# One program for all stages of a two-layer transformer, and a rebuilt experts stage

### What is the reference?

```python
x = x + layernorm(attention(layernorm(x)))        # A: 32 heads of 8, 8 kv heads, rope, causal
x = x + layernorm(ternary_swiglu(layernorm(x)))   # B: 256 -> 704 -> 256
x = x + layernorm(rwkv(layernorm(x)))             # B: time mixing, then channel mixing 256 -> 1024 -> 256
x = x + layernorm(moe(layernorm(x)))              # C: 32 experts, top 6, 96 slots an expert, one shared expert

# moe, after the router: scores = sqrt(softplus(h @ gate.T)), top 6, weights normalized to 1.5
pos   = cumsum(onehot(eid)) - 1                   # slot of a token in its expert; valid if pos < 96
xb    = zeros((32, 97, 256)).at[eid, pos].set(h)  # rows of each expert
inter = silu(xb @ w_gate.T) * (xb @ w_up.T)       # 256 -> 128
yb    = inter @ w_down.T                          # 128 -> 256
y     = sum over the 6 choices of weight * yb[eid, pos]   + shared expert
```

### What does the change do?

- All seven iterations are issued into one block. Semaphores are no longer cleared; each is counted on from iteration to iteration (`Count`). Waits that the meetings stood for are written out.
- In an iteration with both attention and dense work, the products of maximum steps 0, 1 and 2 are issued ahead of the dense stage's transposes.
- The experts are unrolled. Four accumulator tables take the scatters of experts 0 to 23 in turn, tables 0 and 1 those of 24 to 31. Tables 2 and 3 are read back and summed first; the final sum adds that sum to tables 0 and 1.
- Weights have 20 slots instead of 8, and the first 20 experts' weights are loaded from the start of the last iteration with dense work.
- Rows, hidden values and the like move to other scratch tensors, and the weight vector of the slots gets semaphores of its own.
- Two more tables are emptied at the start (`NACC` is 4).

```diff
-NACC = 2
+NACC = 4
+EARLY = 24
+NSLOT = 20
...
+class Count:
+    def __init__(self, sem):
+        self.sem, self.base, self.sum = sem, 0, 0
+    def up(self, n=1):
+        self.sum += n
+        return self.sem, n
+    def to(self, n):
+        return self.sem, self.base + n
...
-        def load_experts(sp, done, p):
-            for q in range(AHEAD):
-                sp.dma_start(tiles["we"][:, q, :], a["we"][AHEAD * p + q]).then_inc(done[q], 16)
+        def load_experts(sp, group):
+            for e in range(4 * group, 4 * group + 4):
+                sp.dma_start(slots_of[e % NSLOT], a["we"][e]).then_inc(experts_in[group], 16)
...
-            with nc.Block() as block:
+            if True:
...
-                    if last:
-                        load_experts(sp, experts_in, 0)
+                    if delay:
+                        sp.wait_ge(*A_done.to(0))
+                        for group in range(NSLOT // 4):
+                            load_experts(sp, group)
...
                     def scores_for_max(s):
...
+                        if s == 0:
+                            pe.wait_ge(*ones_in.to(0))
+                            pe.wait_ge(*stack_in.to(0))
+                            pe.wait_ge(*A_vaug.to(0))
+                            pe.wait_ge(*A_done.to(0))
...
+                    if doA and doB:
+                        for s in range(FIRST):
+                            scores_for_max(s)
                     if doB:
                         transposed(F_T1, 0)
-                        pe.wait_ge(B_hT, 2)
+                        pe.wait_ge(*B_hT.to(2))
                     for s in range(STEPS):
-                        if doA:
+                        if doA and (s >= FIRST or not doB):
                             scores_for_max(s)
...
-            nc.multi_engine_barrier(mybir.ALL_ENGINES, sems_to_clear=range(sems[0].num, sems[-1].num + 1))
+            for count in sems:
+                count.base = count.sum
...
-        iteration(project=0)
...
+        with nc.Block() as block:
+            iteration(project=0)
...
+            iteration(doC=True, last=True)
...
+        def chain(e):
+            return e % NACC if e < EARLY else e % 2
+        def puts(c, before):
+            return sum(chain(e) == c for e in range(before))
...
+            for n, group in enumerate(ALL[2:]):
+                for e in group:
+                    sp.wait_ge(e_xt, e - AHEAD + 1)
+                    sp.wait_ge(e_idx, e - AHEAD + 1)
+                    load_rows(e)
+                for e in group:
+                    sp.wait_ge(e_ys, e + 1)
+                    load_weights(e)
+                if NSLOT // 4 + n < E // 4:
+                    sp.wait_ge(e_y, 4 * n + 4)
+                    load_experts(sp, NSLOT // 4 + n)
+            for c in (2, 3):
+                sp.wait_ge(e_put[c], 16 * puts(c, E))
+            for g in range(B):
+                for c in (2, 3):
+                    sp.dma_start(acc[c][g], d["acc"][c][g * T:(g + 1) * T]...).then_inc(c_early[g], 16)
...
+            for g in range(B):
+                dve.wait_ge(c_early[g], 32)
+                link(dve.tensor_tensor(acc[2][g], acc[2][g], acc[3][g], ALU.add))
             def sums(g):
-                dve.wait_ge(c_in[g], 16 * NACC)
-                total = acc[g][0]
-                link(dve.tensor_tensor(total, total, acc[g][1], ALU.add))
+                dve.wait_ge(c_in[g], 32)
+                total = acc[0][g]
+                link(dve.tensor_tensor(total, total, acc[1][g], ALU.add))
+                link(dve.tensor_tensor(total, total, acc[2][g], ALU.add))
...
             for e in range(E + NACC):
                 if e >= NACC:
                     n = e - NACC
-                    pool.wait_ge(e_put[n % NACC], 16 * (n // NACC + 1))
+                    pool.wait_ge(e_put[chain(n)], 16 * puts(chain(n), n + 1))
                     pool.sem_inc(ye_free, 1)
                 if e < E:
-                    q = e % AHEAD
+                    q, c = e % AHEAD, chain(e)
+                    if puts(c, e):
+                        pool.wait_ge(e_put[c], 16 * puts(c, e))
                     pool.wait_ge(e_idx, e + 1)
                     pool.wait_ge(e_ys, e + 1 + AHEAD)
                     pool.indirect_dma_start(
-                        out=d["acc"][e % NACC], out_offset=...
+                        out=d["acc"][c], out_offset=...
```

More of the change, by code:

```diff
@@ L235, in transformer @@
-        experts_in = [ctx.enter_context(nc.semaphore(f"experts_in{q}")) for q in range(AHEAD)]
-        def load_experts(sp, done, p):
-            for q in range(AHEAD):
-                sp.dma_start(tiles["we"][:, q, :], a["we"][AHEAD * p + q]).then_inc(done[q], 16)
+        qwords = flat(qst[:]).bitcast(F32)
+        kwords = kst[:].rearrange("p a b c -> p (a b c)").bitcast(F32)
+        rows, first, second, small = Scratch(flat(big[:])), Scratch(flat(pp[:])), Scratch(flat(aa[:])), Scratch(flat(bb[:]))
@@ new lines, in transformer @@
+        WE = [P, NC * 2 * EI + C]
+        homes = [Scratch(flat(probs[:])), Scratch(qwords), Scratch(kwords)]
+        slots_of = [homes[0 if n < 10 else 1 if n < 15 else 2].cut(WE) for n in range(NSLOT)]
+        sums = [Scratch(flat(probs[:])), Scratch(qwords), Scratch(kwords), Scratch(flat(r1[:]))]
+        BATCH = [P, NT, C]
+        low, high, mid, one = ([sums[k].cut(BATCH) for _ in range(n)] for k, n in ((0, 7), (1, 4), (2, 4), (3, 1)))
+        parts = {0: low[3:7], 1: high, 2: mid, 3: low[0:3] + one}
@@ new lines, in transformer @@
+        tiles = {
+            "xs": rows.cut([P, AHEAD, C + 1])[0:CAP],
+            "xT": rows.cut([P, AHEAD, NC * CAP]),
+            "the": first.cut([P, AHEAD, EI])[0:CAP],
+            "hid": second.cut([P, AHEAD, EI])[0:CAP],
+            "hidT": small.cut([P, AHEAD, CAP]),
+            "wt": small.cut([P, AHEAD])[0:CAP],
+            "idx": small.cut([P, AHEAD])[0:CAP].bitcast(U32),
+            "ye": Scratch(flat(wck[:])).cut([P, AHEAD, C])[0:CAP],
+            "x6": [z, hB, r2[:].rearrange("p k t -> p (k t)").rearrange("p (j c) -> p j c", c=C), hA],
+            "we": slots_of, "parts": parts, "norm": Scratch(flat(hBT[:])),
+        }
@@ L243, in transformer @@
+        experts_in = [ctx.enter_context(nc.semaphore(f"experts_in{n}")) for n in range(E // 4)]
+        def load_experts(sp, group):
+            for e in range(4 * group, 4 * group + 4):
+                sp.dma_start(slots_of[e % NSLOT], a["we"][e]).then_inc(experts_in[group], 16)
         N_LATER = 19 + 1 + NACC
@@ L426, in norm_stats @@
             at = slice(tiles[0], tiles[-1] + 1)
-            dve.tensor_scalar(ve[:, at], mv[:, at, 1], EPS, None, ALU.add).then_inc(var, 1)
+            dve.tensor_scalar(ve[:, at], mv[:, at, 1], EPS, None, ALU.add).then_inc(*var.up(1))
         def norm_apply(dve, out, src, mv, rs, tiles=range(NT)):
@@ L966, in _ @@
                         deviations(B_var, 9 if doB else 1, B_rs, veB, rsB)
-                    if doC:
-                        pool.wait_ge(C_put, 16 * NT * TOPK)
-                        pool.dma_reset(range(C_put.num, C_put.num + 1))
+                    if last:
+                        pool.wait_ge(*C_put.to(16 * NT * TOPK))
                 @block.vector
@@ new lines, in rotate_queries @@
+                        dve.wait_ge(*A_mm.to(3))
+                        dve.tensor_tensor(r1[:], psum[:, 2:4, :], cos, ALU.mult).then_inc(*A_qk.up(1))
+                        dve.wait_ge(*A_mm.to(4))
+                        dve.tensor_tensor(r2[:], psum[:, 0:2, :], sin, ALU.mult).then_inc(*A_qk.up(1))
+                        dve.wait_ge(*A_qk.to(2))
+                        dve.tensor_tensor(r1[:], r1[:], r2[:], ALU.add).then_inc(*A_rest.up(1))
+                    def rotate_keys():
+                        dve.wait_ge(*A_mm.to(5))
+                        dve.tensor_tensor(kr1, psum[0:WQK, 4, :], rope[0:WQK, 0, :], ALU.mult).then_inc(*A_qk.up(1))
+                        dve.wait_ge(*A_mm.to(6))
+                        dve.tensor_tensor(kr2, psum[0:WQK, 5, :], rope[0:WQK, 1, :], ALU.mult).then_inc(*A_qk.up(1))
+                        dve.wait_ge(*A_qk.to(4))
+                        dve.tensor_tensor(kr1, kr1, kr2, ALU.add).then_inc(*A_rest.up(1))
@@ L1341, in experts_and_sum @@
         x_in = [sem(f"x_in{q}") for q in range(AHEAD)]
+        w_in = [sem(f"wt_in{q}") for q in range(AHEAD)]
+        c_early = [sem(f"c_early{g}") for g in range(B)]
         c_in = [sem(f"c_in{g}") for g in range(B)]
@@ L1345, in experts_and_sum @@
         c_done = [sem("c_done0"), sem("c_done1")]
-        place = Scratch(scratch["we"].t)
-        cuts = [place.cut([P, NT, C]) for _ in range(NACC * B - 1)] + [scratch["last"].cut([P, NT, C])]
-        acc = [[cuts[NACC * g + i] for i in range(NACC)] for g in range(B)]
-        small = scratch["norm"]
+        small = tiles["norm"]
         st, mv, ve, rs, mr, mh = (small.cut(shape) for shape in (
@@ L1354, in experts_and_sum, with groups, banks @@
```

(168 more changed lines are left out.)

618 lines of the change are left out of this document (278 added, 340 removed).

### What does the profiler show before the change?

One profiled execution on the slowest core, in us unless ns is written; L12 is line 12 of the kernel. 1 busy time (PEld: TensorE's weight loads), 2 busy tenths in 40 slices (PEclk: granted clock), 3 DMA queues, 4 the chain that ended last, 5 costly groups with the idle time before them and its releaser, 6 DMA issues. The chain is left out here.

```text
span 1272.8 us, 12671 instructions
## 1 busy us (share of the span) xinstructions
PE 837.9 (66%) x4314; PEld 474.7 (37%) x4364; DVE 684.5 (54%) x1384; ACT 367.6 (29%) x571; POOL 418.9 (33%) x507
## 2 busy tenths in 40 slices
PE   5026675398879878887996878769663458418740
PEld 2013233145434643543473344336322135305530
DVE  6039204278876458877646896653534843403225
ACT  2000581020773132077222206811320201203322
POOL 1000350020772214468130365712155102253553
PEclk9569898599899979999997999979787659658765
DMA  2893015400001721100162000020000000317866
GB/s 66 114 286 110 18 46 124 60 1 5 25 27 52 117 56 38 49 18 35 52 112 45 15 13 22 34 66 5 34 4 1 1 0 1 132 25 189 197 150 201
DMA packets 63955, 80.94 MB, mean 64 GB/s; under 512 B 15093, under 2 KB 49392, under 8 KB 63124
## 3 DMA queue, kind: packets, MB, share of 16 engines
q1 hardware_dynamic: 55704, 73.44, 22.6%
q0 software_dynamic: 8192, 6.74, 2.9%
HBM read 48.34 MB, written 42.40 MB: 71 GB/s over the span
## 5 line engine op out<-in xcount | busy, mean ns | idle before, releaser
L1048 DVE TENSOR_REDUCE negmax<-psum 128x2 f32<-128x256 f32 (+3 forms) x256 | 193.5, 815 | 100.6 <-PE psum L654 99.3
L916 POOL TENSOR_SCALAR_AFFINE_SELECT probs<-probs 128x256 f32<-128x256 f32 x256 | 146.2, 597 | 201.0 <-ACT probs L805 198.1
L805 ACT ACTIVATE probs<-psum 128x1024 f32<-128x1024 f32 x128 | 124.8, 1035 | 262.2 <-PE psum L665 261.7
L652 PE MATMUL psum<-kst,qst 128*128 128x128 bf16 (+3 forms) x489 | 116.2, 305 | 81.7 <-PEq L1310 54.3
L932 POOL DMA_INDIRECT slots_d<-routed,idx x96 | 94.1, 980 | 48.8 <-issue 27.7
L899 POOL TENSOR_TENSOR rsB<-veB,mhalf 128x4 f32<-128x4 f32 (+1 forms) x32 | 27.4, 856 | 245.8 <-DVE veB L427 245.8
L652 PEld LDWEIGHTS psum<-kst,qst 128*128 128x128 bf16 x512 | 51.0, 100 | 147.7 <-issue 75.5
L685 PE MATMUL psum<-probs,vaug 128*32 128x512 f32 (+3 forms) x1024 | 84.8, 474 | 28.1 <-POOL probs L916 20.7
L654 PE MATMUL psum<-causal,identb 128*128 128x128 bf16 x512 | 100.7, 224 | 1.5 <-issue 0.2
L665 PE MATMUL psum<-qst,kst 128*128 128x384 bf16 (+2 forms) x357 | 70.0, 322 | 27.4 <-ACT probs L805 15.2
L924 POOL TENSOR_TENSOR big<-big,z 128x512 f32<-128x512 f32 (+1 forms) x24 | 30.7, 1278 | 136.3 <-DVE big L1055 72.6
(11 more groups left out here) (226 smaller groups left out, 1495.0 us busy)
## 6 DMA issues: line engine op xcount, KB each, us to landing
probs<-in_we SPq DMA_DIRECT2D x32, 384.0 KB, 5.1
heads_d<-hout SPq DMA_DIRECT2D x32, 256.0 KB, 2.0
probs<-acc_d SPq DMA_DIRECT2D x7, 512.0 KB, 7.7
slots_d<-x SPq DMA_DIRECT2D x1, 3468.0 KB, 15.3
qst<-slots_d SPq DMA_DIRECT2D x32, 96.4 KB, 3.5
qparts_d<-probs SPq DMA_DIRECT2D x8, 384.0 KB, 4.5
qst<-qparts_d SPq DMA_DIRECT2D x8, 384.0 KB
acc_d<-x SPq DMA_DIRECT2D x1, 2176.0 KB, 14.3
```

Of the source, the lines that this page charges most:

```text
L652: pe.matmul(psum[:, to, 0:(i + 1) * P], qst[:, j, i * P:(i + 1) * P], kst[:, par, j // 2, 0:(i + 1) * P], start=True, stop=True)
L805: act.activation(probs[:, at + par, 0:OWN], pflat[:, 1024 * par:1024 * par + OWN], ACT.Exp, scale=SCALE).then_inc(sc_exp, 1)
L916: pool.affine_select(out=blocks, in_=blocks, compare_op=ALU.is_ge, fill=0.0, base=0, pattern=[[0, 2], [1, P]], channel_multiplier=-1).then ...
L1048: dve.tensor_reduce(negmax[:, i, 2 * j:2 * j + 2], psum[:, to:to + 2, 0:(i + 1) * P], AX.X, ALU.max, negate=True).then_inc(mx_rd, 1)
```

### How fast was the old version?

| what | value |
|---|---|
| time, median of three runs | 1269.06 us (1267.37 to 1272.5) |
| profiled execution, its own time | 1274.53 us |
| its span from first to last instruction | 1272.8 us |
| busy: TensorE, VectorE, GpSimd, ScalarE | 837.9, 684.5, 418.9, 367.6 us |
| mean granted TensorE clock, as a share of full speed | 0.838 |
| attention stages, with dense work in the later ones | 84 to about 909 us |
| dense work and router of the last sequence | about 912 to 1091 us |
| router's scatter of the last sequence, shared expert | 1092 to 1137 us |
| experts and their scatters | 1137 to 1243 us |
| final sums and normalization | 1243 to 1272 us |

### Did it help?

New time over old: 0.9702, so faster.

The changed kernel takes 1234.53 us (median of four runs, 1225.87 to 1236.96) where the kernel before takes 1270.78 us in the same comparison: a ratio of 0.9702, 95% interval 0.9645 to 0.9759. The profiled execution took 1235.85 us with a span of 1234.1 us, 38.7 us less than the span before.

What follows compares the result with a forecast made beforehand. It took needless meetings at stage boundaries and chained scatter landings in the experts as bounds. It wrote 1269 - 12 - 6 - 24 + 5 = 1222, then said 1226 us for boundary gain possibly swallowed by slower producers; range 1203 to 1250.

Steps and rivals of the forecast that it cites:

- The place of the gain: Stage boundaries, where all engines meet without need, and experts, where scatters wait for earlier landings; 12, 6 and 24 us credited.
- Six such boundaries ... 2 us for each, 12 us: Between stages: removing six meetings of all engines, about 2.7 us at the one shown, saves 2 us each, 12 us.
- About 2 a stage, 6 us: Three stages with attention and dense part: maximum products ahead of transposes keep VectorE from idling; 2 of 5 us credited each.
- Four accumulators and twenty weight blocks take that wait away ... 24 us less: Experts: scatters no longer wait for earlier landings in two accumulators; the stretch needs about 82 us instead of 106.
- the next bound: Experts, once landing waits are gone: the work itself, TensorE busy 68.9 of 106 us, with serial handovers inside each group of four.
- The last eight scatters ... are included: End of the experts: the last eight scatters, again in two chains, are already counted in the 24 us saving.
- reading it early is hidden: Final sums: the early read-back for the added table costs no time.
- The tail: Final sums: adding one more table costs 1.24 us for each of four batches on VectorE, 5 us at the end.
- The way to a slower time: Four scatters share one queue's rate, emptying tables delays first attention 20 us, tail grows 5: about 1282 us; slower given 0.04.

### Why the time came out near the prediction, and which steps missed

The change made the kernel 36 us faster in the median (1270.8 to 1234.5, ratio 0.9702). Two causes carry it, about half each. Taking out the meetings and moving three products forward won 28.1 us up to the last router, and 14.4 of those come from one meeting. Four scatters in flight instead of two, and twenty experts' weights loaded ahead instead of eight, won 20.8 us in the experts: with both put back the stretch took 106.8 us instead of 81.3. Against that stand 7.0 us of a longer drain ahead of the experts and 3.2 us more in the sums: 28.1 - 7.0 + 20.8 - 3.2 = 38.7, which is the difference of the profiled spans.

- **The place of the gain was named rightly**: idle time at the boundaries and between scatters, with busy times nearly unchanged (TensorE 837.9 and 825.1 us, VectorE 684.5 and 692.8).
- **"Six such boundaries ... 2 us for each, 12 us" missed.** It took one meeting, measured where nothing else was going on, for all. The first one costs seven times as much: it waited for SyncE, which had weight loads to issue until 82.9 us, while the first products' operands are there by 69.9 in the changed kernel. With that one meeting put back alone the first maximum went from 70.6 to 84.4 us and the kernel took 1245.8 us. With all six put back it took 1249.0 us, after 5.9 us that this gave back at the drain (below): about 20 us for the six, an estimate from these two numbers, of which the first is 11.3. So the other five come to about 2 us each on average, as forecast, and the first is the one that the price did not fit.
- **"About 2 a stage, 6 us" for the early products came out near in sum, not in its parts.** With the products behind the transposes again the kernel took 1242.4 us, 7.9 more; the fourth and fifth iterations were 6.2 and 6.9 us longer, the third 5.7 us shorter. In the third iteration the products' operands land late, and the transposes, ready since 217 us, wait behind them until 233.7. Program order on TensorE turned a free head start into a stall.
- **"Four accumulators and twenty weight blocks take that wait away ... 24 us less" held in mechanism and nearly in size**: from the first load of rows to the last scatter's issue it is 20.8 us (102.1 to 81.3). Landings on the chain that ended last fell from 62.9 to 28.7 us, and in the middle of the stretch the chain now runs through the experts' own work, about 7.3 us for a group of four: the next bound, the serial handovers inside a group, was named rightly too. With two scatters in flight the stretch took 97.1 us, with eight slots 90.8, with both 106.8. The two act on different engines: GpSimd's waits for landings went from 10.3 to 28.2 us in the one, TensorE's waits for weights from 0.0 to 9.5 in the other.
- **"The last eight scatters ... are included" and "reading it early is hidden" missed.** The last eight scatters go to two tables again while the other two are read back for the final sum. From the issue of scatter 24 to that of 31 it takes 21.8 us; it was 15.3 before. Beside the read-back two of their landings on the chain take 7.66 and 6.04 us (the core's DMA engines move 318 GB/s at the first of them); the last one, when only scatters are left (49 GB/s), takes 3.35. The Trainium skill, page "DMA: Bandwidth & Descriptors", section "Latency and other measured facts", says that a lighter load on HBM makes the fixed cost of a DMA smaller; the trace agrees in direction (7.66 to 3.35 us). That the read-back is what slows them was not tried by an experiment.
- **A term was missing**: GpSimd's drain at the end of the one block. The change also left out the reset of GpSimd's DMA queue, with which the drain there took 0.05 us. Without it the drain takes 7.91 us after 96 indirect DMAs and 2.00 us after 24, when every iteration ends in a meeting; the first load of rows waits for it. So of the 28.1 us won up to the last router, 7.0 were lost again at the one meeting that is left there.
- **The tail** was put at 5 us and measured 3.2: the one more addition of 1.24 us a batch is on the chain as forecast, but the read-back ahead of the sums stands on it with 4.84 us instead of 7.74, which the forecast did not count on.
- **The sum itself was added wrongly.** The prediction's terms, 1269 - 12 - 6 - 24 + 5, make 1232 and not the 1222 that it wrote; its 1226 and its range of 1203 to 1250 started from the slip. That the right sum of 1232 lies so close to 1234.5 is partly luck: 10 us too few at the boundaries stand against the drain that was overlooked (7 us) and against 3 us too many in the experts.
- **The way to a slower time did not open**: four scatters in flight do not just share one rate (with two in flight the stretch was 15.8 us longer). A landing did get longer, 5.3 us in the median against 3.4 with two in flight, but in the middle of the stretch that is off the chain. Emptying two more tables is over by about 123 us, where the profile's row of transfer rates falls from 295 to 28 GB/s; over the whole second iteration the lead shrinks only from 14.4 to 13.0 us.

Left open: why stages with the same code differ by some microseconds between executions, and what the lead lost inside the second iteration (1.4 us) is due to. What it lost inside the third (2.2 us) is less than the early products cost there (5.7). Whether the reset, kept, would have saved the 7 us at the drain was not tried.

### What carries over to other kernels?

Price a meeting by the engine that comes to it last, DMA issuing included, and price each one for itself: here the first of six cost 11 to 14 us and the other five about 2 each on average. When work is moved forward in an engine's order, check that its operands are there at that time, or it holds up what stands behind it. And when a chain of scatters is given more in flight, look at what else the stage waits for: here it needed the weights loaded ahead as well.

### What did the runs show of the hardware?

- Without a reset of GpSimd's DMA queue, its drain at a block's end took longer the more indirect DMAs had been issued since the last one: 7.91 us after 96 and 2.00 us after 24, about 0.083 us each, though all had landed and been waited for. Where the kernel before resets the queue, the drain after 24 took 0.05 us at the same place.
- Issuing one plain load held SyncE for 4 to 10 us when it stood in a list of nineteen (10.35 us for the longest, 7.93 for one of 256 KB), against 0.43 us for the last of the same list.
- A scatter with addition took GpSimd 1.4 us to issue in the median, with two or four in flight, and 3.35 us to land with only scatters on the move, but up to 7.66 beside other transfers.
